# Nine instead of eight chunks of a pass by seven block products, and the plain banks of two passes evacuated by ScalarE

**Profiler page.** One profiled execution on the slowest core, in us unless ns is written; L12 is line 12 of the kernel. 1 busy time (PEld: TensorE's weight loads), 2 busy tenths in 40 slices (PEclk: granted clock), 3 DMA queues, 4 the chain that ended last, 5 costly groups with the idle time before them and its releaser, 6 DMA issues.

```text
span 399.6 us, 4893 instructions
## 1 busy us (share of the span) xinstructions
PE 393.8 (99%) x1840; PEld 326.6 (82%) x1840; DVE 339.0 (85%) x384; ACT 197.9 (50%) x168; POOL 50.8 (13%) x143
## 2 busy tenths in 40 slices
PE   8999999999999999999999999999999999999996
PEld 7888888888888888888888888888888888888884
DVE  3999988888776988889976999889886999889884
ACT  4554543643637655454483355455481455475520
POOL 3185413632500000000000100000000100000000
PEclk9999999999999999999999999999999999999999
DMA  7958564874626997545556697635663996525202
GB/s 256 411 204 311 215 261 159 318 261 165 231 105 235 285 410 284 198 168 206 216 195 226 147 364 278 265 105 212 221 259 151 232 372 239 210 105 215 102 0 105
DMA packets 16134, 88.91 MB, mean 222 GB/s; under 512 B 1856, under 2 KB 1856, under 8 KB 6976
## 3 DMA queue, kind: packets, MB, share of 16 engines
q1 hardware_dynamic: 15120, 80.48, 53.6%
q0 software_dynamic: 704, 7.34, 6.9%
q10 hardware_dynamic: 288, 0.79, 0.7%
HBM read 84.41 MB, written 7.34 MB: 230 GB/s over the span
## 4 chain that ended last, share of the span: by engine, by line
PE 90%; DVE 5%; DMA 3%; issue 1%; ACT 0%; SPq 0%; ACTq 0%; DVEq 0%
PE acc L597 28%; PE acc L598 28%; PE acc L601 28%; DMA raw<-xg 2%; PE acc L706 1%; PE acc L701 1%; PE acc L702 1%; DMA X<-xn 1%; PE acc L687 1%; DVE bn L441 1%; DVE aL L423 1%; DVE hL L465 1%; DVE vf L478 1%; DVE aL L435 1%; DVE xc L456 0%
## 5 line engine op out<-in xcount | busy, mean ns | idle before, releaser
L597 PE MATMUL acc<-aH,V 128*128 128x512 f32 x448 | 176.8, 395 | 0.0
L598 PE MATMUL acc<-aH,V 128*128 128x512 f32 x448 | 175.4, 391 | 0.0
L308 ACT ACTIVATE aH<-raw 128x2048 fp32r<-128x2048 f32 (+1 forms) x67 | 118.1, 1762 | 70.4 <-PE acc L601 70.0
L423 DVE TENSOR_TENSOR aL<-raw,aH 128x2048 fp32r<-128x2048 f32 (+1 forms) x67 | 139.3, 2095 | 9.5 <-ACT aH L308 9.5
L601 PE MATMUL acc<-aL,V 128*128 128x512 f32 x448 | 128.4, 391 | 0.2 <-DVE aL L423 0.2
L601 PEld LDWEIGHTS acc<-aL,V 128*128 128x128 f32 x448 | 84.0, 188 | 18.9 <-DVE aL L423 0.6
L597 PEld LDWEIGHTS acc<-aH,V 128*128 128x128 f32 x448 | 84.2, 188 | 17.6 <-issue 0.2
L598 PEld LDWEIGHTS acc<-aH,V 128*128 128x128 f32 x448 | 84.2, 188 | 17.3
L312 ACT ACTIVATE aH<-S 128x2048 fp32r<-128x2048 f32 x24 | 46.1, 1919 | 48.6 <-PE acc L601 31.0
L429 DVE TENSOR_TENSOR aL<-S,aH 128x2048 fp32r<-128x2048 f32 x24 | 54.9, 2289 | 11.9 <-ACT aH L312 11.9
L412 DVE TENSOR_TENSOR S<-raw 128x1024 f32<-128x1024 f32 x24 | 29.4, 1226 | 4.5 <-DMA raw<-adj 2.2
(11 more groups left out here) (62 smaller groups left out, 264.2 us busy)
## 6 DMA issues: line engine op xcount, KB each, us to landing
raw<-adj SPq DMA_DIRECT2D x64, 1024.0 KB, 5.0
X<-xn SPq DMA_DIRECT2D x16, 256.0 KB, 5.4
w2s<-w SPq DMA_DIRECT2D x16, 256.0 KB, 2.8
raw<-xg SPq DMA_DIRECT2D x3, 1024.0 KB, 6.3
out<-res POOLq DMA_DIRECT2D x3, 1024.0 KB, 8.4
res<-xt POOLq DMA_DIRECT2D x1, 1024.0 KB, 7.6
out<-res SPq DMA_DIRECT2D x4, 256.0 KB, 2.5
raw<-xg ACTq DMA_DIRECT2D x1, 512.0 KB, 6.8
```

Source lines behind the costliest of these rows:

```text
L308: nc.scalar.activation(high_of(g)[:, 0:blocks], raw_of(c)[:, 0:blocks], ACT.Copy).then_inc(aH_ready, 2)
L423: nc.vector.tensor_tensor(low_of(g)[:, 0:blocks], raw_of(c)[:, 0:blocks], high_of(g)[:, 0:blocks].bitcast(f32), ALU.subtract).then_inc(aL_ ...
L597: nc.tensor.matmul(acc[:, bank], weights[0], high_of(g)[:, b], start=first, stop=False)
L598: return nc.tensor.matmul(acc[:, bank], weights[1], high_of(g)[:, b], start=False, stop=False)
```

**Starting point.**

| what | value |
|---|---|
| time, median of 3 runs | 401.5 us (401.2 to 401.68) |
| the profiled execution | 401.42 us, span 399.6 us |
| TensorE matmul (PE) busy | 393.8 us, 99% of the span, 1840 matmuls |
| VectorE (DVE) busy | 339.0 us, 85% |
| ScalarE (ACT) busy | 197.9 us, 50% |
| GpSimd (POOL) busy | 50.8 us, 13% |
| mean granted TensorE clock | 0.998 |
| HBM read and written | 84.41 MB and 7.34 MB, 230 GB/s over the span |
| chain that ended last | PE 90%, DVE 5%, DMA 3%, issue 1% |

**Reference program.**

```python
h = maximum(layernorm(x), 0)                    # x: 4096 x 256
support = concatenate((adj @ h, adj, g_x), 1)   # adj: 4096 x 4096, g_x: 4096 x 256
return x + support @ weight + bias              # weight: (256 + 4096 + 256) x 256
```

**Patch.**

`FAST` gets nine pairs instead of eight, with other places in the pass. For passes 1 and 2 VectorE no longer joins the fast sums `E`, the plain banks and the bias in `res`. GpSimd stores `E` with an adding DMA into the output, ScalarE writes plain bank plus bias to `res`, and that goes to the output in a second adding DMA. The next pass's first sums of blocks wait for the store of `E` to have landed. The last pass ends as before, and `res` lies elsewhere in SBUF. The diff of what the prediction speaks of:

```diff
-FAST = (1, 3, 5, 7, 8, 10, 12, 13)
+FAST = (1, 2, 4, 5, 7, 8, 10, 11, 13)
...
             for p in range(PASSES - 1):
                 pool.wait_ge(out_filled, 16 * (p + 1))
+                if p:
+                    pool.wait_ge(epart, 4 * p)
+                    pool.dma_start(out[p], E[:], accum_op=ALU.add).then_inc(e_stored, 16)
+                    pool.wait_ge(e_stored, 16 * p)
                 pool.wait_ge(complete, 4 * (p + 1))
                 pool.dma_start(out[p], res[:], accum_op=ALU.add).then_inc(out_stored, 16)
                 pool.wait_ge(out_stored, 16 * (p + 1))
...
-            def finish_first():
-
-                act.wait_ge(bias_loaded, 16)
+            def finish(p):
+
+                if p == 0:
+                    act.wait_ge(bias_loaded, 16)
+
+                    act.wait_ge(vL_ready, PAIRS)
+                    act.wait_ge(tL_ready, len(FAST))
+                    act.wait_ge(t4L_ready, len(FAST))
+                else:
+                    act.wait_ge(out_stored, 16 * p)
                 for j in range(4):
-                    act.wait_ge(summed, 4 * first_group(STEPS - 1) + j + 1)
-                    nc.scalar.activation(res[:, j], acc[:, j], ACT.Identity, bias=bias_s[:, j % 2:j % 2 + 1])\
-                        .then_inc(complete, 1)
+                    act.wait_ge(summed, 4 * first_group(p * STEPS + STEPS - 1) + j + 1)
+                    nc.scalar.activation(res[:, j], acc[:, (C11 if p else 0) + j], ACT.Identity,
+                                         bias=bias_s[:, j % 2:j % 2 + 1]).then_inc(complete, 1)
...
                 a_high(c)
-                if c == STEPS + 1:
-                    finish_first()
+                if c % STEPS == 1:
+                    finish(pass_of(c) - 1)
...
                 if pass_of(c) >= 2:
-                    dve.wait_ge(complete, 4 * pass_of(c))
+                    dve.wait_ge(e_stored, 16 * (pass_of(c) - 1))
...
-            def finish(p):
-
-                if p == 1:
-                    dve.wait_ge(bias_loaded, 16)
-                if p == PASSES - 1:
-                    dve.wait_ge(added, 1)
-                    rest = res
-                else:
-                    dve.wait_ge(epart, 4 * p)
-                    dve.wait_ge(out_stored, 16 * p)
-                    rest = E
+            def finish_last():
+                dve.wait_ge(bias_loaded, 16)
+                dve.wait_ge(added, 1)
                 for j in range(4):
-                    bank_done(p, j)
...
-                if c % STEPS == 0 and pass_of(c) >= 2:
-                    finish(pass_of(c) - 1)
                 if c % STEPS == STEPS - 1:
                     fast_sums(pass_of(c))
-            finish(PASSES - 1)
+            finish_last()
```

More of the change, by code:

```diff
@@ L96, in build @@
         aL = sb("aL", [P, 3, 4, G], f32r)
-        res = sb("res", [P, 4, G])
         bias_s = sb("bias_s", [P, FH])
@@ L128, in build @@
         S = sb("S", [P, 4, G])
+        res = sb("res", [P, 4, G])
         E = S
@@ L159, in build @@
         out_stored, tail_stored, out_filled = sem("out_stored"), sem("tail_stored"), sem("out_filled")
+        e_stored = sem("e_stored")
         block = ctx.enter_context(nc.Block())
@@ L514, in fast_sums @@
                     nc.vector.tensor_tensor(res[:], E[:], res[:], ALU.add).then_inc(added, 1)
-            def finish(p):
-                if p == 1:
-                    dve.wait_ge(bias_loaded, 16)
-                if p == PASSES - 1:
-                    dve.wait_ge(added, 1)
-                    rest = res
-                else:
-                    dve.wait_ge(epart, 4 * p)
-                    dve.wait_ge(out_stored, 16 * p)
-                    rest = E
+            def finish_last():
+                dve.wait_ge(bias_loaded, 16)
+                dve.wait_ge(added, 1)
                 for j in range(4):
-                    bank_done(p, j)
-                    nc.vector.scalar_tensor_tensor(out=res[:, j], in0=acc[:, C11 + j],
-                                                   scalar=bias_s[:, j % 2:j % 2 + 1], in1=rest[:, j],
-                                                   op0=ALU.add, op1=ALU.add).then_inc(complete, 1)
+                    bank_done(PASSES - 1, j)
+                    nc.vector.scalar_tensor_tensor(out=res[:, j], in0=acc[:, C11 + j], scalar=bias_s[:, j % 2:j % 2 + 1],
+                                                   in1=res[:, j], op0=ALU.add, op1=ALU.add).then_inc(complete, 1)
             moments(0)
```

**Estimate beforehand.** TensorE was taken to bound the kernel: -2.05 us of matmuls, +1.4 us of waits and +0.1 us give -0.5 us; as the lead might hold, it took -1.1 us, so 400.4 us, range 399.2 to 401.7.

**Effect.** New time over old: 1.0149, so slower.

The changed kernel takes 407.48 us (median of 4 runs, 406.45 to 408.34), the kernel before 401.45 us beside it (401.2 to 401.68). The ratio is 1.0149, 95% interval 1.0124 to 1.0175: the change makes the kernel 6 us slower, though it has nine matmuls less. The profiled execution took 407.75 us, its span is 405.9 us, and the granted TensorE clock was 1.000. TensorE runs 1831 matmuls in place of 1840.

A forecast was written before the change was run, and what follows sets the result against it.

The forecast's parts named there:

- a lead of 2.0 us after the first pair of fast chunks: VectorE ahead of TensorE by 2.0 us, as the pair's second slot comes free only when TensorE ends the plain chunk.
- The prediction's own way to a slower kernel: Store lands 2 us late, pairs lose 1.2 us a group, TensorE waits over 1 us a pass: 402.5 us; slower 0.16.
- a loss of 1.4 us in three passes: TensorE waits about 0.5 us a pass once VectorE's lead is used up after three more groups.
- the 2.05 us saved: Nine matmuls removed over three passes at 0.227 us each on TensorE, all on the path.
- 15.8 us: VectorE's time for plain, fast, fast, against TensorE's 15.0 us for 66 matmuls: 0.8 us of lead lost a group.
- "No cost" for the store of `E`: Pass's end: store starts about 212.4 us, needs 8.4 us, lands where the sums start today, 221.0 us.
- GpSimd's extra sums of blocks of V in pass 0: Pass 0 gains one combination, costing up to 0.2 us.

**Why the prediction was wrong.**

The prediction said 400.4 us, range 399.2 to 401.7, and held a faster kernel for the likeliest. Measured were 407.48 us, 6 us over the kernel before. It named the right mechanism and got its size wrong: with the new order a plain chunk (24 matmuls) is followed by two fast ones (21 matmuls each), and in such a group VectorE, which makes the sums of blocks and the low parts, falls behind TensorE.

**The main cause.** With nine fast chunks a pass, VectorE cannot deliver the last plain chunk's low parts in time. In pass 2 it has them 70.9 us after the last bank of the pass before, and TensorE wants them after 67.3 us. TensorE waits for the 3.6 us between: the pass took 90.82 us, where three matmuls less should give 87.3 us. With half of the low parts of the sums left out in passes 2 and 3, and everything else as in the change, these passes took 87.45 and 87.24 us and the kernel 400.61 us.

**The step that failed: a lead of 2.0 us after the first pair of fast chunks, in every pass.** I worked it out from the moment when TensorE frees a slot for the high and low parts. That bounds VectorE only where it is ahead, and so it is in pass 1. There the low parts of the plain chunk after the first pair are done 20.25 us after the last bank (153.09 - 132.84), and 98 matmuls stand before them, 22.3 us: a lead of 2.0 us. That pass lost 0.84 us, where I had 0.5 us. In passes 2 and 3 VectorE is behind, and no slot bounds it. In pass 2 it starts its sums after the last bank, 222.99 us against 221.04 us, and needs 8.84 + 7.17 = 16.0 us to the sums of the next pair, at 239.00 us. The same low parts are done at 243.87 us, 22.83 us after the last bank and 0.5 us too late. There was no lead: TensorE waited already here. The lines are DVE's low parts (the plain chunk's done at 241.59 + 2.28 us) and the matmuls that waited for them:

```profile
241.59 3.95 DVE L435 TENSOR_TENSOR aL<-raw,aH 128x2048 fp32r<-128x2048 f32 x2
...
243.93 1.19 PE L602 MATMUL acc<-aL,V 128*128 128x512 f32 x4 [0.37 <-DVE aL L435]
```

These 0.5 us and three more groups at 1.0 us each make 3.5 us, and pass 2 lost 3.5 us. The prediction's own way to a slower kernel, a late store and dearer groups, stopped at 402.5 us, as it started from the same lead. The forecast was a loss of 1.4 us in three passes, and 0.84 + 3.52 + 3.20 = 7.6 us were lost. Less the 2.05 us saved and with 0.76 us more at the start of the program, that makes the 6.3 us between the two traces.

**A group costs 16.0 us, not 15.8 us.** The second fast chunk adds 7.2 us. I had left out the gaps between the instructions, and put 0.3 us for a wait that took 0.44 us. VectorE loses 1.0 us a group instead of 0.8 us, which is 0.7 us a pass over the three groups that follow the first.

**"No cost" for the store of `E` was wrong by about 1 us in passes 2 and 3 each.** The prediction had the store of the added-up fast products land just where the next pass's sums start. It takes 8.7 us, close to the 8.4 us I took. But GpSimd issues it 0.6 us after the last addition, and the sums start 1.95 us after the last bank, 1.06 us later than before. With the nine chunks alone and the old end of the passes the kernel took 406.24 us, and passes 2 and 3 were 1.07 and 0.79 us shorter. The same store cost next to nothing with the eight chunks in their old places (401.93 us against 401.6 us), since single fast chunks leave VectorE 1.4 us a pair of chunks, 10.2 us less 8.84 us. The 7.3 us in which VectorE waits for the store look like the whole culprit and are not. With the store left out altogether, so that the sums start 5.4 us ahead of the last bank, the kernel took 402.7 us: 4.8 us less than with it, but still more than the kernel before. And with the wait kept and half of the low parts of the sums left out it took 400.61 us.

**The ninth chunk, not the pairs alone.** With eight fast chunks in the new places the kernel took 401.55 us, and TensorE waited for no low parts, though the groups were as long. The ninth chunk puts 2.6 us of sums ahead of the low parts of the plain chunk before it, and it moves the last fast chunk, and with it `E` and the next pass's first sums, later: from 1.9 us before the last bank to 1.95 us after it. No run separates the two.

**What held.** The matmuls go at 0.227 us each, and three less save 0.68 us of a pass once VectorE keeps up: the two passes with less work for VectorE took 87.45 and 87.24 us. Pass 1, where nothing was left out, never showed its saving. GpSimd's extra sums of blocks of V in pass 0 cost nothing that the traces show. The end of the program didn't change.

Not tried is a ninth chunk at other places than these.

**What to carry to other kernels.**

Where an engine off the critical path is 85% busy, work out its time from the first thing that it can't do ahead to each deadline, and compare with the time of the bound engine up to there. Its share of the span says little: here the share stayed at 85%, and the stretch that counts went from fitting to 3.6 us too long. A free slot bounds an engine that is ahead, an operand bounds one that is behind, and a lead has to be worked out for each pass with the one that ends last.

Trading matmuls for sums pays only as long as the sums' engine ends before the deadline. The last such trade can cost more than its own work, as here the next pass's sums wait for its end.

**What the runs showed of the hardware and the profile.**

The idle time in the view of waits is smaller than what TensorE lost: nine waits showed 4.8 us, and 7.6 us were lost. A matmul's modelled duration (0.39 us) is longer than the distance between two starts (0.23 us), which hides 0.16 us of each wait, 1.4 us of nine. After each wait the four held matmuls took 1.05 us to the next start instead of 0.91 to 0.94 us, about 1 us for nine. The rest, some 0.3 us, I can't place.

The adding store of 1 MB took 8.7 us to landing, while a load of 1 MB took 5.9 us (median in the page of the kernel after). While it was under way a load of adj took 8.6 us:

```profile
out<-S POOLq DMA_DIRECT2D x1, 1024.0 KB, 8.8
raw<-adj SPq DMA_DIRECT2D x1, 1024.0 KB, 8.6
```

These are the DMA issues of the kernel after between 213 and 224 us: KB, us to landing. Taking the two such stores out left VectorE's later groups at 16.0 us (237.21 to 253.23 us), so the store acted through its wait and not through the loads. On such a wait the Trainium skill, "DMA: Bandwidth & Descriptors", section "Rules for kernel authors", says that an accumulating DMA beside another access of the same bytes needs the earlier DMA's semaphore; that is why `res` waits for the store of `E`. No run here tried it without.
